# Transposed attention weights copied out of PSUM in one copy of 1024 columns instead of two of 512

### What does this kernel compute?

```python
def _L0_gnn_ref(inputs, graph, W, b_lin, b):
    h = jnp.einsum('bnc,cd->bnd', inputs, W) + b_lin
    scores = jnp.einsum('bnd,bmd->bnm', h, h) * graph[None, :, :]
    scores = jnp.where(scores == 0.0, NEG, scores)
    attention = jax.nn.softmax(scores, axis=2)
    return jnp.einsum('bnm,bmd->bnd', attention, h) + b
...
def _L3_gnn_ref(h, adj_matrix, W, a):
    Wh = jnp.einsum('bnf,fo->bno', h, W)
    a1, a2 = (a[:Fout, 0], a[Fout:, 0])
    s1 = Wh @ a1
    s2 = Wh @ a2
    e = s1[:, :, None] + s2[:, None, :]
    e = jnp.where(e >= 0, e, ALPHA * e)
    e = jnp.where(adj_matrix[None] == 0, -jnp.inf, e)
    attention = jax.nn.softmax(e, axis=-1)
    h_prime = jnp.einsum('bij,bjo->bio', attention, Wh)
    return h_prime
x = _layernorm(x + _L0_gnn_ref(x, adj, ...), axis=-1)
x = _layernorm(x + _L1_gnn_ref(x, adj, ...), axis=-1)
x = _layernorm(x + _L2_gnn_ref(x, ...), axis=-1)
x = _layernorm(x + _L3_gnn_ref(x, adj, ...), axis=-1)
```

### Which lines change?

The two PSUM tensors of 512 columns become one of 1024; its halves keep their old names for their other users. TensorE makes all 8 transposes after one wait for the copy of the tile before, and signals once, after the last. ScalarE waits for that signal and copies all 1024 columns with one instruction. The count of copied tiles goes up by one per tile instead of two.

```diff
-        psT = [ps("psT0", [P, HN]), ps("psT1", [P, HN])]
+        psTT = ps("psT", [P, N])
+        psT = [psTT[:, 0:HN], psTT[:, HN:N]]
...
                         pe.wait_ge(A["exp_done"], s)
+                        if k.prev or r >= 2:
+                            pe.wait_ge(A["pt_done"], s - 1)
                         for half in range(2):
-                            if k.prev or r >= 2:
-                                pe.wait_ge(A["pt_done"], s * 2 - 3 + half)
                             for m in range(HT):
                                 blk = half * HT + m
                                 tr = nc.tensor.transpose(psT[half][:, m * P:(m + 1) * P],
                                                          T[:, tile % 4, blk * P:(blk + 1) * P], ident[:])
-                            tr.then_inc(A["tr_done"], 1)
+                        tr.then_inc(A["tr_done"], 2)
...
-                            pe.wait_ge(A["pt_done"], b * 16 + (r - 1) * 2)
+                            pe.wait_ge(A["pt_done"], b * 8 + r - 1)
...
-                        for half in range(2):
-                            act.wait_ge(A["tr_done"], s * 2 - 1 + half)
-                            nc.scalar.copy(PT[:, hq, half * HT:(half + 1) * HT, j * P:(j + 1) * P],
-                                           v4(psT[half][:])).then_inc(A["pt_done"], 1)
+                        act.wait_ge(A["tr_done"], s * 2)
+                        nc.scalar.copy(PT[:, hq, :, j * P:(j + 1) * P], v4(psTT[:])).then_inc(A["pt_done"], 1)
```

### What did one profiled run look like?

How to read it: one execution, slowest core, us unless ns; L and a number is a source line. 1 busy time by engine, 2 the same in 40 slices (tenths; PEclk the granted TensorE clock), 3 DMA queues, 4 the chain that set the end, 5 groups by cost and what they waited for, 6 DMA issues and landing times.

```text
span 857.0 us, 13994 instructions
## 1 busy us (share of the span) xinstructions
PE 779.8 (91%) x4010; PEld 570.3 (67%) x4010; DVE 628.1 (73%) x1634; ACT 539.7 (63%) x1071; POOL 216.7 (25%) x346
## 2 busy tenths in 40 slices
PE   5899999999999999997749999998799999999985
PEld 2566666666666668883339988997666665666642
DVE  2677777877779676776866767734888888898883
ACT  6877787686776856658303445443677777777771
POOL 0110000000000000004011111210558667767771
PEclk9999999999999999998959999999699999999998
DMA  8331011020000000000000000000001011101001
GB/s 317 159 123 50 2 50 49 0 73 0 0 0 1 0 1 0 0 1 0 0 1 1 26 24 0 0 1 25 0 2 50 14 37 49 30 31 37 25 13 37
DMA packets 22964, 26.32 MB, mean 31 GB/s; under 512 B 1168, under 2 KB 18832, under 8 KB 22928
## 3 DMA queue, kind: packets, MB, share of 16 engines
q1 hardware_dynamic: 22928, 25.90, 8.9%
HBM read 17.50 MB, written 4.19 MB: 25 GB/s over the span
## 4 chain that ended last, share of the span: by engine, by line
PE 34%; DVE 15%; issue 7%; POOL 4%; ACT 2%; DMA 2%; SPq 0%; DVEq 0%; POOLq 0%; ACTq 0%
PE psS L803 7%; PE psS L847 5%; PE psO L288 4%; PE psS L832 3%; PE psT L269 3%; DVE arena L528 3%; PE psO L890 2%; PE psB L890 2%; DVE arena L534 2%; DMA arena<-X 2%; DVE arena L559 2%; PE psS L853 1%; DVE stats L1098 1%; POOL arena L775 1%; DVE stats L565 1%
## 5 line engine op out<-in xcount | busy, mean ns | idle before, releaser
L288 PE MATMUL psO<-arena 128*128 128x512 f32 x512 | 240.2, 595 | 0.8 <-ACT arena L458 0.8
L447 ACT COPY arena<-psT 128x512 f32<-128x512 f32 x256 | 138.2, 592 | 92.1 <-PE psT L269 92.1
L269 PE MATMUL psT<-ident,arena 128*128 128x128 f32 x1024 | 138.1, 279 | 19.2 <-ACT arena L417 18.6
L417 ACT ACTIVATE arena<-arena,negmax 128x1024 f32<-128x1024 f32 x128 | 148.8, 1162 | 9.4 <-POOL negmax L764 8.8
L269 PEld LDWEIGHTS psT<-ident,arena 128*128 128x128 f32 x1024 | 118.8, 143 | 44.5 <-ACT arena L417 19.7
L288 PEld LDWEIGHTS psO<-arena 128*128 128x128 f32 x512 | 88.7, 191 | 68.7 <-issue 68.6
L534 DVE SCALAR_TENSOR_TENSOR arena<-arena,scol 128x1024 f32<-128x1024 f32 x64 | 90.9, 1420 | 12.8 <-POOL arena L767 12.7
L514 DVE SCALAR_TENSOR_TENSOR arena<-psS,G 128x1024 f32<-128x1024 f32 x64 | 77.8, 1216 | 21.5 <-PE psS L236 20.7
L767 POOL TENSOR_SCALAR arena<-arena,scol 128x1024 f32<-128x1024 f32 x64 | 78.5, 1230 | 48.1 <-DVE small L528 48.1
L520 DVE CUSTOM_DVE_ANT_0 arena<-psS,arena 128x1024 f32<-128x1024 f32 x64 | 78.3, 1224 | 11.2 <-DVE arena L514 8.7
L528 DVE CUSTOM_DVE_ANT_0 arena<-psS,G 128x1024 f32<-128x1024 f32 x64 | 77.6, 1214 | 3.3 <-issue 2.4
(11 more groups left out here) (149 smaller groups left out, 1230.9 us busy)
## 6 DMA issues: line engine op xcount, KB each, us to landing
arena<-xt_dram SPq DMA_DIRECT2D x8, 512.0 KB, 3.6
X<-adj_dram SPq DMA_DIRECT2D x4, 1024.0 KB, 10.4
X<-adjt_dram SPq DMA_DIRECT2D x4, 1024.0 KB, 12.0
X<-x_dram SPq DMA_DIRECT2D x8, 512.0 KB, 4.1
arena<-X SPq DMA_DIRECT2D x8, 512.0 KB, 3.0
out_dram<-arena SPq DMA_DIRECT2D x16, 256.0 KB, 2.3
wl2S<-wl_dram SPq DMA_DIRECT2D x1, 192.0 KB, 8.7
w<-w_dram SPq DMA_DIRECT2D x2, 64.0 KB, 7.6
```

Of the source, the lines that this page charges most:

```text
L269: tr = nc.tensor.transpose(psT[half][:, m * P:(m + 1) * P], T[:, tile % 4, blk * P:(blk + 1) * P], ident[:])
L288: mm = nc.tensor.matmul(psO[:], hN[:, q, m, :], PT[:, hq, m, :], start=(m == 0), stop=(m == NT - 1))
L417: nc.scalar.activation(T[:, r % 4, :], T[:, r % 4, :], ACT.Exp, bias=negmax[:, i:i + 1], scale=-1.0 if L == 3 else 1.0, accum_out=sums[:, ...
L447: nc.scalar.copy(PT[:, hq, half * HT:(half + 1) * HT, j * P:(j + 1) * P], v4(psT[half][:])).then_inc(A["pt_done"], 1)
```

### How fast was the old version?

| | before |
|---|---|
| median of 3 runs | 858.38 us (858.35 to 859.29) |
| the profiled execution | 858.77 us, span 857.0 us |
| TensorE busy | 779.8 us (91%) |
| VectorE busy | 628.1 us (73%) |
| ScalarE busy | 539.7 us (63%) |
| GpSimd busy | 216.7 us (25%) |
| layer 0, layer 3 in the span | up to about 300 us, from about 600 us |

### What was predicted before the run?

TensorE was taken to bound layer 0; in layer 3 TensorE, VectorE and the loop over ScalarE take turns. Terms of 2 us and 0.4 us gave 858.4 + 2.4 = 860.8 us; forecast 860.6 us, range 857.8 to 865.5.

### What happened to the run time?

The kernel now needs 0.53% more time.

| | before | after |
|---|---|---|
| median | 858.65 us (858.04 to 859.29, 6 runs) | 863.13 us (861.26 to 865.62, 6 runs) |
| ratio | | 1.0053 (95% interval 1.0036 to 1.0069) |
| the profiled execution | 858.77 us, span 857.0 us | 862.28 us, span 860.6 us |
| ScalarE busy | 539.7 us | 531.0 us |
| TensorE's wait for exponentials before the transposes | 18.6 us | 22.5 us |

The kernel became about 4.5 us slower. The six times of the kernel after spread over 4.4 us, those of the kernel before over 1.3 us; 41 later executions of the kernel before went from 856.75 to 864.24 us, so the wider spread is not shown to come from the change.

The account below looks back on a forecast made before the run.

Parts of the forecast that it names:

- A copy of 1024 columns saves about 0.05 us against the pair: ScalarE's PSUM copies: 1.01 us instead of 1.07 us per tile, or 6 us over 128 tiles, mostly where it had idled.
- The copy starts about 0.45 us later, the next transposes 0.4 us later: Loop over ScalarE: the copy waits for four more transposes, about 0.45 us; exponential and next transposes about 0.4 us later.
- Layer 0 hides it: Layer 0: TensorE comes to the transposes later than the exponential's end, so the 0.4 us delay was expected to be absorbed.
- In layer 3 a wait for VectorE, GpSimd and a load absorbs most of it: Layer 3: the chain of waits returns to VectorE, GpSimd and a load, which absorbs most of the 0.4 us delays.
- TensorE waits for exponentials at 29 places; all at 0.4 us would be 12 us, and a fifth is kept, 2 us: TensorE's 18.6 us of waits, mostly in layer 3 and at layer ends: 2 us of the possible 12 us was charged.
- half of all waits stretching: Slow case for TensorE's waits for exponentials: if half of them stretch, the kernel takes 865 us; no separate chance given.
- 0.4 us for the last tile of either layer: End of layers 0 and 3: the last tile's product waits for its copy, charged 0.4 us.

### Why was the prediction right about the direction and too small in its sum?

**The main cause.** The change takes away an overlap. Before, ScalarE copied the first 512 columns while TensorE made the last four transposes; now the copy waits for all eight. The exponential sits behind that copy, and the next transposes behind the exponential, so the loop transposes - copy - exponential - transposes became 0.3 to 0.4 us longer. It costs time where TensorE has little else to do, above all in the first batch of layer 3. With the late, wide copy in that batch alone (7 of 128 tiles) the kernel took 863.19 us, 1.0047 of the kernel before, while the full change took 863.13 us, 1.0053. With the two copies and the two PSUM tensors kept, and both copies only made to wait for all eight transposes, it took 866.27 us, 1.0087: the wait is the cause, not the width of the copy nor the PSUM tensor.

**How the batch loses it.** TensorE and ScalarE in the kernel before, first batch of layer 3:

```profile
605.80 1.97 PE L269 MATMUL psT<-ident,arena 128*128 128x128 f32 x8 [0.32 <-ACT arena L417]
609.58 1.97 PE L269 MATMUL psT<-ident,arena 128*128 128x128 f32 x8 [1.81 <-ACT arena L417]
...
613.37 1.09 PE L269 MATMUL psT<-ident,arena 128*128 128x128 f32 x8 [0.96 <-ACT arena L417]
614.30 1.85 PE L350 MATMUL psB<-wa,arena 128*128 128x4 f32 x16
616.33 1.97 PE L269 MATMUL psT<-ident,arena 128*128 128x128 f32 x8 [0.18 <-ACT arena L417]
...
606.95 0.59 ACT L447 COPY arena<-psT 128x512 f32<-128x512 f32 x1 [0.74 <-PE psT L269]
607.80 0.59 ACT L447 COPY arena<-psT 128x512 f32<-128x512 f32 x1 [0.27 <-PE psT L269]
608.29 1.15 ACT L417 ACTIVATE arena<-arena,negmax 128x1024 f32<-128x1024 f32 x1
```

and in the kernel after:

```profile
603.99 1.97 PE L270 MATMUL psT<-ident,arena 128*128 128x128 f32 x8 [0.33 <-ACT arena L418]
608.19 1.97 PE L270 MATMUL psT<-ident,arena 128*128 128x128 f32 x8 [2.24 <-ACT arena L418]
...
612.40 1.97 PE L270 MATMUL psT<-ident,arena 128*128 128x128 f32 x8 [1.39 <-ACT arena L418]
614.17 3.41 PE L351 MATMUL psB<-wa,arena 128*128 128x4 f32 x16
617.44 1.95 PE L270 MATMUL psT<-ident,arena 128*128 128x128 f32 x8
...
605.99 1.01 ACT L447 COPY arena<-psT 128x1024 f32<-128x1024 f32 x1 [1.59 <-PE psT L270]
606.90 1.15 ACT L418 ACTIVATE arena<-arena,negmax 128x1024 f32<-128x1024 f32 x1
```

When the last transpose is done, before only the second copy is left (0.49 us from 607.80 to the exponential at 608.29), after the whole wide one (0.91 us from 605.99 to 606.90): 0.42 us, and by just that the next transposes are later, 4.20 us after the first ones instead of 3.78 us. The six steps from one block of transposes to the next took 3.78, 3.79, 2.96, 3.78, 2.96 and 3.54 us before, and 4.20, 4.21, 5.04, 4.19, 3.33 and 3.54 us after: 3.70 us in all. Four of them differ by 0.37 to 0.42 us, the loop itself. The third differs by 2.08 us, and 1.56 us of that are the small matmuls that took 3.41 instead of 1.85 us: they ran at the half clock.

**The clock.** Windows around this batch, first before, then after (granted clock third from the end):

```profile
605.00:615.00 10.00, 6.90 (x39) 5.70 (x37) 8.77 (x10) 7.25 (x14) 5.45 (x7) 0.61 0.00 1
615.00:625.00 10.00, 9.43 (x50) 7.29 (x50) 8.39 (x12) 7.13 (x15) 6.65 (x10) 0.83 0.00 0
```

```profile
605.00:615.00 10.00, 6.37 (x30) 5.57 (x28) 9.21 (x11) 5.37 (x8) 4.88 (x7) 0.50 0.00 0
615.00:625.00 10.00, 8.86 (x42) 7.24 (x41) 7.38 (x9) 6.05 (x10) 5.84 (x9) 0.71 0.00 0
```

TensorE comes into layer 3 at 1.2 GHz, the lower of its two levels; in both traces the clock fell while TensorE stood idle for 2.68 us, waiting for ScalarE. With the shorter loop it was granted 2.4 GHz again 17 us later, fell back once and had it for good after 24 us; with the longer loop, in which it idled more (6.37 us busy of 10 instead of 6.90), it stayed at 1.2 GHz for 27 us in one piece. All four traces with the late copy in this batch show those 27 us (the change; the wide copy in this batch alone; in all of layer 3 alone; two copies that both wait for eight transposes). The four traces in which the first of two copies starts early there do not: three rose after 17 us, one had full clock in between and a half-clock stretch of 14 us. The Trainium skill, page "TensorE: Matmul & The Clock Gate", section "What's actually happening", says that the throttled state is the default and that activity of the engine releases it; these two traces agree, as the emptier TensorE got its clock back later. In them the later clock made a delay of about 2.1 us into 3.7 us. When the clock comes back also moves by itself: with the wide copy in layer 0 only and the two copies of before in layer 3, the same small matmuls met the half clock, and the batch took 1.5 us more than in the trace of before. And the delay is there without a lower clock over the whole run: two of the six executions of the kernel after had a mean granted clock of 0.969 and 0.971, no lower than in the usual executions of the kernel before (0.961 to 0.969), and took 862.84 and 861.26 us. No run holds the clock fixed, so the 1.6 us are a reading of one pair of traces.

**Point by point.**

- "A copy of 1024 columns saves about 0.05 us against the pair": right. From the copy's start to the exponential's start it is 0.91 us, before 0.96 us; all copies together kept ScalarE busy for 129.6 instead of 138.2 us. The Trainium skill, page "ScalarE: Activation LUTs", section "What ACT_TABLE_LOAD costs", gives 186 ns and 0.833 ns per column for an ACTIVATE with immediate scale and bias. Taken for the copies too, this gives an estimate of 1039 ns for the wide one and 612 ns for the narrow one; the trace has 1013 and 592 ns, so it agrees to some 3%.
- "The copy starts about 0.45 us later, the next transposes 0.4 us later": right for the first half (1.10 instead of 0.67 us after the first transpose), and for the second 0.30 us in a steady step of layer 3, 0.42 us in its first batch.
- "Layer 0 hides it": right but for its end. From 46 to 289 us the distance of the traces stays within 0.03 us. Its last batch, where the scores have run out and nothing lies between product and transposes, lost 0.75 us. The kernel before, then the kernel after:

```profile
289.33 1.88 PE L288 MATMUL psO<-arena 128*128 128x512 f32 x4
291.36 1.09 PE L269 MATMUL psT<-ident,arena 128*128 128x128 f32 x8
```

```profile
287.67 1.88 PE L289 MATMUL psO<-arena 128*128 128x512 f32 x4
290.07 1.09 PE L270 MATMUL psT<-ident,arena 128*128 128x128 f32 x8 [0.52 <-ACT arena L418]
```

- "In layer 3 a wait for VectorE, GpSimd and a load absorbs most of it": right for the steady batches. They run up to 0.6 us late and get it back within the batch. Between 634 and 820 us ScalarE's wait for GpSimd before the exponentials fell from 7.2 to 1.0 us, while TensorE's wait for the exponentials only went from 9.2 to 9.5 us.
- "TensorE waits for exponentials at 29 places; all at 0.4 us would be 12 us, and a fifth is kept, 2 us": this is the step that failed. The sum treated the 29 waits alike and let one fraction stand for all (a fifth of 12 us is moreover 2.4 us). They are not alike: 19 of them lie in the middle batches of layer 3, which give the delay back, and 5 in its first batch. There nothing absorbs it: the tight steps pay in full, 2.1 us, and the later clock adds 1.6 us, so this batch alone costs 3.7 us in the trace. Timed with the late copy in this batch only, the kernel is at 1.0047 of before.
- The clock had no term in the sum. The forecast of 860.6 us (the sum itself gives 860.8 us) was 2.2 us above the kernel before, and 4.5 us were measured. That the range up to 865.5 us held the result is partly luck: its upper side was worked out from half of all waits stretching, which is not what happened.
- "0.4 us for the last tile of either layer": 0.75 us at the end of layer 0. Whether that stays is not shown: by the start of layer 3 the distance had moved from -0.90 to -1.81 us, but in three kernels with the layer 0 of before it moved there too, by -0.9, -0.4 and +0.9 us. The last batch of layer 3 gave 1.3 us, but mostly in a stretch of half clock after 835 us in which four matmuls took 3.44 instead of 1.88 us. With the wide copy in the middle batches only such a stretch is there too; with it in all of layer 3 but not in layer 0, and with two late copies everywhere, it is not, and the last batch then costs 0.4 us. The kernel before has one 11 us earlier, which cost it nothing by 833 us.

**What stays open.** With the wide copy in the six middle batches of layer 3 alone the kernel took 860.88 us, 1.0023 (1.0009 to 1.0036) of before, more than the 0.8 us that the steps of these batches show; whether the change makes the stretch of half clock after 835 us likelier, or three traces met it by chance, can't be told from one trace for each kernel. Nor is it shown why two late copies cost 3 us more than one wide late copy. The parts also don't add up exactly (1.0047 for the first batch and 1.0023 for the middle ones against 1.0060 for layer 3 as a whole), which lies within their intervals.

### What carries over to other kernels?

Two narrow PSUM copies can be worth more than one wide one when they sit inside a loop between engines: what is left to do after the last transpose counts (0.49 against 0.91 us here), not the sum of the copies. To price such a delay, don't spread an average over all waits: take the stretches one by one, and look first at those where the engine that waits has no side work, such as the first batch of a phase. If TensorE enters such a stretch at its lower clock, a longer loop can go with a longer time at that clock (27 instead of 17 us here), so add the cost of the matmuls in that stretch at half clock.

### What was not expected of the hardware?

A few tenths of a microsecond per step went with a change in when the clock was granted: 27 us at 1.2 GHz in one piece in all four traces with the longer loop, 17 us or less in one piece in the four with the shorter. That is one execution each; the clock can't be followed in the others. And four executions out of 41 of the kernel before came out near 863.5 us (862.91 to 864.24), with a mean granted clock of 0.956 to 0.957 instead of 0.961 to 0.969, so between two executions of one kernel a few microseconds can come with the clock alone.
